# Order of the expert blocks in a mixture-of-experts stage, and the place of the last iteration's row scatters

**Profiler page.** How to read it: one execution, slowest core, us unless ns; L and a number is a source line. 1 busy time by engine, 2 the same in 40 slices (tenths; PEclk the granted TensorE clock), 3 DMA queues, 4 the chain that set the end, 5 groups by cost and what they waited for, 6 DMA issues and landing times.

```text
span 556.4 us, 13603 instructions
## 1 busy us (share of the span) xinstructions
PE 468.4 (84%) x4464; PEld 404.8 (73%) x4464; DVE 372.9 (67%) x1061; ACT 253.1 (45%) x575; POOL 295.1 (53%) x340
## 2 busy tenths in 40 slices
PE   2697998797997997998988876798995999889972
PEld 2495886675875876867867655787994999888871
DVE  2626568778578778777777967647862556777874
ACT  1433534434533525334344331553563677667651
POOL 0324324247657568378378572261675667556560
PEclk9989897997997996996997955787999999999995
DMA  9483316117227145255145153462427667888654
GB/s 314 140 259 96 120 40 189 31 58 220 75 74 228 61 115 185 64 148 154 51 152 187 57 154 92 130 196 81 145 93 223 209 190 230 290 277 270 183 146 146
DMA packets 57843, 84.50 MB, mean 152 GB/s; under 512 B 8299, under 2 KB 47087, under 8 KB 57648
## 3 DMA queue, kind: packets, MB, share of 16 engines
q1 hardware_dynamic: 47840, 62.69, 38.0%
q0 software_dynamic: 8368, 20.03, 10.1%
q10 hardware_dynamic: 1568, 0.91, 0.5%
HBM read 43.92 MB, written 41.64 MB: 154 GB/s over the span
## 4 chain that ended last, share of the span: by engine, by line
PE 55%; DVE 22%; issue 10%; ACT 5%; DMA 4%; POOL 4%; SPq 1%; DVEq 0%; ACTq 0%; POOLq 0%
PE mid L1318 12%; PE mid L1301 6%; PE mid L1302 6%; PE mid L1303 6%; PE ps_s L1301 4%; PE ps_s L1303 3%; PE ps_s L1302 3%; PE ps_pt L1547 3%; PE ps_pt L1386 2%; PE ps_s L1375 2%; PE ps_o L1400 2%; DVE fr L1207 2%; PE mid L1325 2%; POOL expert_pages L550 2%; DMA arena<-in_xT_dram 2%
## 5 line engine op out<-in xcount | busy, mean ns | idle before, releaser
L600 POOL DMA_INDIRECT expert_rows<-arena x89 | 88.5, 995 | 64.2 <-ACT arena L814 46.3
L550 POOL DMA_INDIRECT expert_pages<-arena,dest x96 | 94.1, 980 | 41.1 <-issue 24.8
L515 POOL TENSOR_TENSOR arena<-arena,rinv 101x592 f32<-101x592 f32 x32 | 38.8, 1212 | 89.9 <-DVE rinv L919 89.8
L1318 PE MATMUL mid<-wp_s,arena 128*128 128x256 f32 (+1 forms) x288 | 69.7, 394 | 10.2 <-DMA arena<-in_xT_dram 10.2
L1301 PE MATMUL ps_s<-wexp_h,fr 128*128 (+1 forms) x216 | 65.9, 305 | 5.7 <-DVE fr L1207 5.0
L1318 PEld LDWEIGHTS mid<-wp_s,arena 128*128 128x128 f32 (+1 forms) x288 | 47.7, 172 | 25.9 <-issue 12.4
L1303 PE MATMUL ps_s<-wexp_h,fr 128*128 (+1 forms) x216 | 62.6, 290 | 0.0
L1302 PE MATMUL ps_s<-wexp_l,fr 128*128 (+1 forms) x216 | 62.5, 290 | 0.0
L652 ACT ACTIVATE arena<-arena 101x592 f32<-101x592 f32 x32 | 22.7, 710 | 82.8 <-DVE arena L911 82.8
L1301 PE MATMUL mid<-w_h,fr 128*37 128x256 f32 (+2 forms) x176 | 51.6, 293 | 3.0 <-DVE fr L925 2.6
L1213 DVE TENSOR_TENSOR arena<-arena,ps_s 128x256 f32<-128x256 f32 x54 | 22.6, 418 | 46.4 <-ACT arena L796 45.2
(11 more groups left out here) (176 smaller groups left out, 1217.1 us busy)
## 6 DMA issues: line engine op xcount, KB each, us to landing
arena<-expert_pages SPq DMA_DIRECT2D x89, 136.0 KB, 2.7
arena<-expert_rows SPq DMA_DIRECT2D x18, 512.0 KB, 4.6
expert_pages<-zero_s SPq DMA_DIRECT2D x6, 1224.0 KB, 9.2
arena<-in_wexp_dram SPq DMA_DIRECT2D x17, 384.0 KB, 3.2
arena<-in_xT_dram SPq DMA_DIRECT2D x7, 888.0 KB, 6.0
arena<-normed_rows SPq DMA_DIRECT2D x18, 128.0 KB, 2.9
out_dram<-arena SPq DMA_DIRECT2D x18, 128.0 KB
residual_rows<-arena SPq DMA_DIRECT2D x16, 128.0 KB, 1.8
```

The source lines that it names most:

```text
L515: pool.tensor_tensor(probs(u), probs(u), rinv[0:SPAN, u % 2, :, None].to_broadcast([SPAN, HEADS, N]), ALU.mult).then_inc(S["s_norm"], 1)
L550: pool.indirect_dma_start(out=pages, out_offset=bass.IndirectOffsetOnAxis(ap=dest[0:ROWS[t], i % 2, t, k:k + 1], axis=0), in_=xrow[0:ROWS[ ...
L600: pool.indirect_dma_start(out=yk, out_offset=bass.IndirectOffsetOnAxis(ap=homes_i[:, q:q + 1], axis=0), in_=ystage[:, q % YRING], in_offse ...
L1318: m = pe.matmul(bank("patch", i, t)[0:ROWS[t], 0:D], x_s[:, c, tile(t)], wp_s[:, c], start=(c == 0), stop=(c == PC - 1))
```

**Starting point.**

| what | value |
|---|---|
| median of 3 runs | 558.54 us (557.49 to 558.96) |
| the profiled execution | 558.27 us |
| its span | 556.4 us |
| TensorE busy | 468.4 us, 84% |
| VectorE busy | 372.9 us, 67% |
| ScalarE busy | 253.1 us, 45% |
| GpSimd busy | 295.1 us, 53% |
| result scatters, L600 | 89, 88.5 us busy |
| page scatters, L550 | 96, 94.1 us busy |
| mean granted TensorE clock | 0.888 of full |

**Reference program.**

```python
h = embed(x); h = concatenate([cls_tok, h], axis=1)          # (64, 37, 256)
h = h + attention(layernorm(h))                              # 16 heads
xf = layernorm(h).reshape(T, 256)                            # T = 2368
scores = sigmoid(xf @ gate_w.T); s = scores + gate_bias      # 16 experts
keep = best 2 of 4 groups; idx = top 4 experts of those
h1 = einsum('td,eid->tei', xf, w1); h3 = einsum('td,eid->tei', xf, w3)
y = einsum('tei,edi,te->td', silu(h1) * h3, w2, comb)        # comb: scores at idx
z = silu(xf @ ws1.T) * (xf @ ws3.T) @ ws2.T                  # shared expert
return h + y + z
```

**Patch.** Steps 8 to 11 work on pages 8 to 15 and steps 12 to 15 on shared blocks 8 to 15, where it was the other way round. The facts of pages 8 to 15 are read at step 5, where that was at step 9. GpSimd issues the twelve scatters of the last iteration's rows behind the sixteenth result scatter, where that was behind the eighth. From block 32 on the order is the same.

```diff
--- before.py
+++ after.py
@@ -52,8 +52,8 @@
 FULL, FULL_FROM = 24, 5
 BLOCKS = NS + PAGES
 
-EARLY_BLOCKS = [("shared", n) for n in range(0, 8)] + [("page", n) for n in range(0, 8)] + \
-    [("shared", n) for n in range(8, EARLY)] + [("page", n) for n in range(8, FULL)]
+EARLY_BLOCKS = [("shared", n) for n in range(0, 8)] + [("page", n) for n in range(0, 16)] + \
+    [("shared", n) for n in range(8, EARLY)] + [("page", n) for n in range(16, FULL)]
 WORK = EARLY_BLOCKS + [("page", n) for n in range(FULL, PAGES)] + [("shared", n) for n in range(EARLY, NS)]
 BLOCK_OF = {n: m for m, (kind, n) in enumerate(WORK) if kind == "page"}
 STEPS = BLOCKS // 2
@@ -607,7 +607,7 @@
             for k in range(TOPK):
                 to_pages(ITERS - 2, k)
             for q in range(PAGES):
-                if q == GROUP:
+                if q == 2 * GROUP:
                     for k in range(TOPK):
                         to_pages(ITERS - 1, k)
                 scatter(q)
```

**Estimate beforehand.** TensorE was taken to pace the expert stage, but where the change acts, the chain from the twelve scatters through the page loads to VectorE binds. 558.5 + 10.3 (delay) + 0.7 (clock) = 569.5 us, range 566.5 to 572.5.

**After the run.** The edit cost 1.7% of the run time.

The changed kernel took 568.63 us in the median (566.09 to 570.07, 6 runs), the kernel before 558.94 us beside it (557.49 to 560.79, 6 runs). The ratio is 1.0169, with a 95% interval of 1.0144 to 1.0194, so the change costs about 9.5 us (8.0 to 10.8); the two medians lie 9.7 us apart.

What follows compares the result with a forecast made beforehand.

Steps and rivals of the forecast that it cites:

- this chain and its lack of slack: Behind step 17: twelve scatters, then eight page loads, then VectorE's 7.89 us wait; any delay of the twelve moves all behind.
- The prediction's own rival: Steps before the twelve: earlier pages speed them up by as much, stall unchanged, 558 us; chance of within 0.3% was 0.03.
- the moved facts and shared results: Expert stage steps: work of the facts group and shared results only changes steps, zero, give or take 1 us.
- Size of the delay: GpSimd's queue: eight more result scatters at 1.29 us each start the twelve near 408.9 instead of 398.6, 10.3 us later.
- scatters taken out from behind the twelve earn nothing: GpSimd's queue behind the twelve: eight scatters fewer there gain nothing, since GpSimd catches up while VectorE waits.
- The 0.7 us for the clock: Behind VectorE's wait: a stall of 18 instead of 8 us may hold the granted clock down longer, adding 0.7 us.

**Why the prediction was right.**

The forecast was 569.5 us in a range of 566.5 to 572.5, slower with a chance of 0.95; the kernel took 568.63 us against 558.94 us before, ratio 1.0169 (1.0144 to 1.0194).

**The main cause.** Pages 24 to 31 can be loaded only when all twelve scatters of the last iteration's rows are in memory, and behind step 17 VectorE waits for those loads to read the pages' facts (weight, expert, home row). The change puts eight more result scatters ahead of the twelve in GpSimd's queue, which runs in order. From the first product of the expert stage (step 0) the twelve start 11.47 us later (57.45 against 45.98 us), and VectorE's wait grows from 7.89 to 16.21 us. The prediction named this chain and its lack of slack. Experiments that move only that place bear it out in both directions. With the old block order and the twelve two results earlier the kernel took 0.5% less (0.2 to 0.8); with the twelve eight results later it took 3.56% more (3.25 to 3.87). With the new block order and the twelve four results earlier than in the change, 0.79% more than before (0.46 to 1.12) was left of 1.69%. In the table the times are the ratios in us.

| kernel | the twelve start, from step 0 | facts of pages 24 to 31 | time against before |
|---|---|---|---|
| old order, behind the sixth result | 4.22 us earlier | 4.83 us earlier | -2.8 us (-4.5 to -1.1) |
| new order, behind the twelfth | 5.89 us later | 4.22 us later | +4.4 us (2.6 to 6.2) |
| new order, behind the sixteenth (the change) | 11.47 us later | 9.40 us later | +9.5 us (8.0 to 10.8) |
| old order, behind the sixteenth | 21.93 us later | 19.86 us later | +19.8 us (18.1 to 21.6) |

**The rival, that the block order itself costs the time, falls.** The old order with the late scatters lost 19.8 us, the new order with the same late scatters 9.5 us. The prediction's own rival falls too: that the earlier pages speed up the steps before the twelve by as much, so that the stall and the 558 us stay. Product by product the steps were no faster, and the twelve started 11.47 us later. The prediction counted the moved facts and shared results as zero, give or take 1 us. They were not quite nothing. The product of step 13, behind which the last two of the sixteen results come, stands 52.68 us behind step 0 in the changed kernel and 52.03 us before, and 52.6 to 52.7 against 52.0 us in all kernels of the new and the old order. These 0.65 us go into the delay of the twelve.

**Size of the delay: 10.3 us forecast, 11.47 us measured.** This is the term that was sized too small. The prediction packed the eight result scatters at 1.29 us each, and took the results to come early enough for that. They are not packed: before each pair GpSimd stands idle for 0.49 to 0.85 us until ScalarE has written the results, and the pairs start 2.76 to 2.78 us apart, the length of a step. The steps set the pace. Of the 1.2 us that were missing, 0.65 are those of step 13; most of the rest is that the sixteenth scatter started 3.48 us behind that step's product, and not 3.05.

**A step that failed: scatters taken out from behind the twelve earn nothing.** The prediction said so because GpSimd has time there. But the sync engine's eight page loads run beside them. From the landing of the last of the twelve to the facts it took 10.08 us beside eight result scatters in the kernel before and 8.86 us beside two in the changed one. That gives 1.22 us back. Three experiments continue the row: 10.32 us beside eight, 9.22 us beside five, 8.86 us beside two. With the old block order kept and the twelve eight results later, the loads also had two scatters beside them in place of eight and took the same 1.22 us less, of which 0.71 us is the landing of the last load (2.73 against 2.02 us). In the changed kernel 0.27 us is that landing and 0.95 us the faster issue of the loads, of which about 0.44 us goes with the block order: each load then waits for one semaphore less. Another 0.85 us came back because the last of the twelve landed in 2.18 instead of 3.03 us. The kernel with the old block order and the twelve two results earlier also showed 2.18 us, with the same result scatters behind them, so that part can't be put down to the change.

**The 0.7 us for the clock did not come.** From the facts to the end both kernels took the same time, 130.85 and 130.93 us. The extra time at half clock (0.50 from 424 to 433 us) lies inside the wait, and the little that TensorE had to do in it was done by 436 us, ahead of the facts. The dip behind the wait was there before. The step across it took 5.28 us against 5.03 us, and 4.62 to 5.76 us in the other traces, with no growth from the shortest wait to the longest. Still, one trace of each kernel cannot settle 0.7 us: four steps behind the facts the changed kernel was 0.46 us behind and by step 40 it was 0.70 us ahead, and the same stretch to the end took between 128.4 and 131.7 us in the four experiments. No run shows why.

The sum forecast 11.0 us. The trace gives 11.47 - 0.85 - 1.22 + 0.08 = 9.5 us: the delay was 1.2 us too small, two gains of together 2.1 us were left out, and 0.7 us for the clock was too much. The chain that the prediction named is the cause; that these errors left the sum within 1.5 us of the trace is partly luck.

**Why the later place cannot simply be undone.** With the new block order and the scatters back behind the eighth result the kernel took 0.95% more than before (0.63 to 1.26). The wait at the facts is gone there, but ScalarE stood 10.07 us for one of the six buffers that the results go through in turn: result 14 needs the one of scatter 8, which stands behind the twelve. The same 15 us of scatters block one side or the other once the results come earlier.

**What to carry to other kernels.**

In a queue that runs in order, find the entries that others wait for last, and count what stands ahead of them: here four pairs of result scatters cost 11.47 us, about a step of 2.76 us for each pair. If the entries ahead wait for their own producers, count in the producers' pace and not in the queue's. Before moving such a block ahead, check the ring that the entries behind it empty, since the wait comes out there.

**What the runs showed of the hardware.**

Eight page loads of the sync engine took 8.9 us beside two scatters of GpSimd and 10.1 to 10.3 us beside eight; from issue to landing the median was 2.2 us and 2.7 to 3.1 us. An indirect scatter of 128 rows kept GpSimd for 0.98 us and the next began 1.29 us after it, with rows of 1,024 bytes; with rows of 1,088 bytes it was 0.96 to 0.99 us and 1.27 to 1.29 us. Behind the wait the granted clock was still 1.00 when TensorE took up work (at about 428 us before, 439 us after) and fell to 0.50 only 0.5 to 1.4 us later (0.74 in the stretch 428 to 429 us before, 0.83 in 440 to 441 us after), for some 3 us. That was so in the changed kernel too, although there the clock had already been at 0.50 and back within the same wait.
